# A graph attention kernel: node rows read in runs of 2 KB, and small steps of the first stage moved from VectorE to ScalarE and GpSimd

## The edit

- x is read so that a partition holds four consecutive rows of x (one run of 2 KB in memory) in place of four rows 128 apart (four runs of 512 B). The reordering of nodes into column sets moves from the columns of the transposed tile to the choice of the tile that the evacuation writes.
- The denominator columns of uv: their high part goes to ScalarE (one copy per half), their low part to GpSimd (one subtraction per half).
- The four copies of s1 to one column per block (s1col) go to ScalarE.
- The scaling of the column factors (bscaled) goes to ScalarE, in one instruction.
- The maximum of s2: four reductions over 512 columns and one over four become one reduction over the 64 turned columns; the negated maxima go to GpSimd.
- VectorE's order around the first products changes; the column means come two groups of steps later.

```diff
...
-    x_quarters = x.rearrange("(g m p) f -> g p m f", g=NQ, p=P)
+    x_quarters = x.rearrange("(g i p m) f -> g p i m f", g=NQ, p=P, m=GP)
...
-        x_sb = uv_flat[:, 0:2 * NB * F].bitcast(f32).rearrange("p (m g f) -> p m g f", g=NQ, f=F)
+        x_sb = uv_flat[:, 0:2 * NB * F].bitcast(f32).rearrange("p (i g m f) -> p i g m f", i=XP, g=NQ, f=F)
...
+        hn_t_parts = [t[:, GP * i:GP * (i + 1), :] for t in (hn_t_low, hn_t_high[:, :, :]) for i in range(2)]
...
-                eng.dma_start(x_sb[:, GP * i:GP * (i + 1), g, :], x_quarters[g, :, GP * i:GP * (i + 1), :])\
+                eng.dma_start(x_sb[:, i, g, :, :], x_quarters[g, :, i, :, :])\
...
-        def by_set(group):
-
-            return group.rearrange("f (k g b) -> f k g b", k=NK, g=NQ)
+        def by_set(gr):
+
+            return hn_t_parts[gr // GP].rearrange("f t (k n) -> f k t n", k=NK)[:, gr % GP, :, :]\
+                .rearrange("f t (g b) -> f t g b", g=NQ)
 
         def by_node(bank_):
 
-            return bank_[:, :].rearrange("f (g b k) -> f k g b", g=NQ, k=NK)
+            return bank_[:, :].rearrange("f (g t b) -> f t g b", g=NQ, t=NK)
...
+        def den_columns(h, column):
+
+            sets = slice(NJ // NH * h, NJ // NH * (h + 1))
+            return uv[:, sets, :].rearrange("p j (w c) -> p j w c", c=UW)[:, :, :, column]
+
+        def den_values(h):
+
+            return bexp[:, :, NJ // NH * h:NJ // NH * (h + 1)].rearrange("p w j -> p j w")
...
             pool.wait_ge(s2_step, 1)
             pool.partition_all_reduce(small[:, 1:2], small[:, 0:1], P, RMAX).then_inc(s2max_ready, 1)
+            pool.wait_ge(s2max_ready, 1)
+            pool.tensor_scalar(small[:, 4:5], small[:, 1:2], -1.0, None, ALU.mult).then_inc(s2_step, 1)
+            pool.tensor_scalar(small[:, 5:6], small[:, 1:2], -ALPHA, None, ALU.mult).then_inc(s2_step, 1)
+
+            def den_lows(h):
+
+                pool.wait_ge(den_high, h + 1)
+                pool.tensor_tensor(den_columns(h, R + F), den_values(h), den_columns(h, F), ALU.subtract)\
+                    .then_inc(den_low, 1)
+
             for gr in range(G):
+                if gr % NT == 0:
+                    den_lows(gr // NT)
                 for w in range(1 if gr in LOW_DVE else 2):
                     pool.wait_ge(high_ready, 2 * gr + w + 1)
                     low_part(pool, gr, w).then_inc(low_pool, 1)
...
             act.activation(small[:, 12:13], small[:, 7:8], ACT.Exp)
             s2_rows(3)
-            signs(0, 0, (1,))
+            signs(0, 0, (1, 2))
+
+            def den_highs(h):
+
+                act.wait_ge(bexp_ready, 3)
+                act.activation(den_columns(h, F), den_values(h), ACT.Copy).then_inc(den_high, 1)
+
+            def s1_columns():
+
+                act.wait_ge(s1bias_ready, XP)
+                for s in range(NS):
+                    rows = slice(32 * s, 32 * s + 32)
+                    ins = act.activation(s1col[rows, :], s1bias[rows, :, s], ACT.Copy)
+                ins.then_inc(s1col_ready, 1)
 
             def high_parts(gr):
 
...
             act.activation(bexp[:, 0, :], s2_turned[:, :, 0], ACT.Exp, bias=small[:, 4:5]).then_inc(bexp_ready, 1)
             act.activation(bexp[:, 1, :], s2_turned[:, :, 0], ACT.Exp, bias=small[:, 5:6],
                            scale=ALPHA).then_inc(bexp_ready, 1)
-            signs(0, 0, (2, 3))
+            act.wait_ge(weights_step, 7)
+            act.wait_ge(bexp_ready, 2)
+            act.activation(bscaled[:, :, :], bexp[:, :, :], ACT.Copy, scale=small[:, 8:9]).then_inc(bscaled_ready, 1)
+            signs(0, 0, (3,))
+            act.wait_ge(bscaled_ready, 1)
+            act.activation(bexp[:, :, :], bexp[:, :, :], ACT.Copy, scale=FP16_TOP).then_inc(bexp_ready, 1)
 
             high_parts(0)
+            den_highs(0)
...
             high_parts(7)
+            act.wait_ge(h_mm, G // 2)
+            act.wait_ge(mean_mm, 1)
+            den_highs(1)
+            s1_columns()
             high_parts(8)
...
+                dve.wait_ge(weights_step, 6)
+                dve.tensor_scalar(small[:, 8:9], small[:, 6:7], FP16_TOP, None, ALU.mult).then_inc(weights_step, 1)
...
-            def s2_largest(i):
+            def s2_largest():
+
+                dve.wait_ge(s2_turned_parts, XP)
+                dve.reduce_max(small[:, 0:1], s2_turned[:, :, 0], AX.X).then_inc(s2_step, 1)
+
+            def s2_turn(i):
 
                 dve.wait_ge(s2_copied, i + 1)
-                dve.reduce_max(small[:, 8 + i:9 + i], s2row[:, 512 * i:512 * (i + 1)], AX.X).then_inc(s2_maxima, 1)
-
-            def s2_turn(i):
-
                 if i == 0:
                     wait_normalised(dve, GP - 1)
                 dve.transpose(s2_turned[:, 16 * i:16 * (i + 1), :].rearrange("p (t k) a -> p t k a", k=NK),
                               s2row[:, 512 * i:512 * (i + 1)].rearrange("p (t b k) -> p t k b", b=32, k=NK))\
...
-            def denominators(h):
-
-                sets = slice(NJ // NH * h, NJ // NH * (h + 1))
-                for w in range(2):
-                    dve.tensor_scalar(uv[:, sets, UW * w + F], bexp[:, w, sets], FP16_TOP, None,
-                                      ALU.mult).then_inc(den_ready, 1)
-                dve.wait_ge(den_ready, 4 * h + 2)
-                for w in range(2):
-                    dve.scalar_tensor_tensor(uv[:, sets, UW * w + R + F], bexp[:, w, sets], FP16_TOP,
-                                             uv[:, sets, UW * w + F], ALU.mult, ALU.subtract)\
-                        .then_inc(den_ready, 1)
-
             def constants():
 
 
-                dve.wait_ge(s1bias_ready, XP)
-                for s in range(NS):
-                    rows = slice(32 * s, 32 * s + 32)
-                    ins = dve.tensor_copy(s1col[rows, :], s1bias[rows, :, s])
-                ins.then_inc(s1col_ready, 1)
                 dve.wait_ge(s1col_ready, 1)
+                dve.wait_ge(s2_step, 3)
...
-            s2_largest(0)
             s2_turn(0)
             s1_turn(0)
             evacuate((11,))
             s1_copy(0)
             first_edges(0)
             evacuate((13,))
-            s2_largest(1)
             s2_turn(1)
             evacuate((15,))
+            s2_turn(2)
+            s2_turn(3)
+            s2_largest()
+            s1_turn(1)
             first_edges(1)
-            s2_largest(2)
-            s2_turn(2)
-            s2_largest(3)
-            dve.wait_ge(s2_maxima, XP)
-            dve.reduce_max(small[:, 0:1], small[:, 8:12], AX.X).then_inc(s2_step, 1)
-            s2_turn(3)
-            dve.wait_ge(s2max_ready, 1)
-            dve.tensor_scalar(small[:, 4:5], small[:, 1:2], -1.0, None, ALU.mult).then_inc(s2_step, 1)
-            dve.tensor_scalar(small[:, 5:6], small[:, 1:2], -ALPHA, None, ALU.mult).then_inc(s2_step, 1)
-            s1_turn(1)
-            wait_evacuated(dve, G - 1)
-            dve.reduce_sum(colmean[:, :], colsum[:, :], AX.X).then_inc(mean_step, 1)
-            dve.wait_ge(mean_step, 1)
-            dve.tensor_scalar(colmean_rep, ones[:, :], colmean[:, :], 1.0 / N,
-                              ALU.mult, ALU.mult).then_inc(mean_step, 1)
             s1_copy(1)
-
-
-            dve.wait_ge(bexp_ready, 2)
-            dve.wait_ge(weights_step, 6)
-            for w in range(2):
-                dve.tensor_scalar(bscaled[:, w, :], bexp[:, w, :], small[:, 6:7], FP16_TOP,
-                                  ALU.mult, ALU.mult).then_inc(bscaled_ready, 1)
-            dve.wait_ge(bscaled_ready, 2)
...
+            def column_means():
+
+                wait_evacuated(dve, G - 1)
+                dve.reduce_sum(colmean[:, :], colsum[:, :], AX.X).then_inc(mean_step, 1)
+                dve.wait_ge(mean_step, 1)
+                dve.tensor_scalar(colmean_rep, ones[:, :], colmean[:, :], 1.0 / N,
+                                  ALU.mult, ALU.mult).then_inc(mean_step, 1)
+
+
+            dve.wait_ge(bscaled_ready, 1)
             scaled_factors(0)
+            codes(0, 0)
             s1_turn(2)
-            codes(0, 0)
-            denominators(0)
             low(0)
+            masks(0, 0, first=True)
             scaled_factors(1)
-            masks(0, 0, first=True)
+            column_means()
...
             scaled_factors(7)
-            dve.wait_ge(h_mm, G // 2)
-            denominators(1)
             scaled_factors(8)
             codes(0, 2)
             scaled_factors(9)
...
                 pe.wait_ge(low_pool, lows_pool(gr))
                 pe.wait_ge(low_dve, lows_dve(gr))
                 if gr % NT == 0:
-                    pe.wait_ge(den_ready, 4 * (gr // NT) + 4)
+                    pe.wait_ge(den_low, gr // NT + 1)
                     pe.wait_ge(masks_ready, 2 * (gr // NT) + par + 1)
                 ins = products(par, par, gr)
                 if gr % NT == NT - 1:
```

More of the change, by code:

```diff
@@ L211, in build @@
         rstd_ready = sem("rstd_ready")
-        s2_maxima = sem("s2_maxima")
         s2_turned_parts = sem("s2_turned_parts")
```

(13 more changed lines are left out.)

## What the kernel has to compute

```python
h = jnp.maximum(_layernorm(x, axis=-1), 0.0)       # eps 1e-5, no scale or shift
h = h @ W
s1, s2 = h @ a[:128, 0], h @ a[128:, 0]
e = jax.nn.leaky_relu(s1[:, None] + s2[None, :], negative_slope=0.2)
attention = jax.nn.softmax(jnp.where(adj > 0, e, -9e15), axis=1)
out = x + jax.nn.elu(attention @ h)
```

## Where the time went without the edit

| what | value |
|---|---|
| time, median of 3 runs | 996.28 us (995.88 to 998.19) |
| the profiled execution's own time | 996.89 us |
| its span in the profile | 995.1 us |
| TensorE busy over the span | 953.9 us (96%) |
| VectorE | 882.3 us (89%) |
| ScalarE | 639.0 us (64%) |
| GpSimd | 726.8 us (73%) |
| chain that ended last | PE 88%, DVE 5%, SyncE's queue 3% |

### One profiled run, no edit

The page is one execution under the profiler, slowest core; times in us unless marked ns, Lnnn a source line. Parts: engine busy times, 40 slices in busy tenths (PEclk is TensorE's granted clock), DMA queues, the critical chain, the costliest instruction groups (busy, mean ns, idle before and its releaser), DMA issues.

```text
span 995.1 us, 24325 instructions
## 1 busy us (share of the span) xinstructions
PE 953.9 (96%) x8487; PEld 836.9 (84%) x8611; DVE 882.3 (89%) x1202; ACT 639.0 (64%) x806; POOL 726.8 (73%) x1027
## 2 busy tenths in 40 slices
PE   3787999999999999999999999999999999999997
PEld 2466788888888888888888888888888888888886
DVE  7889998998889888988998888988998889889984
ACT  4775776666667766666667766666667766666670
POOL 4357987768886877778887768778877877778800
PEclk9999999999999999999999999999999999999999
DMA  7445698879977988889788879897988987898820
GB/s 227 174 185 214 215 341 304 296 293 318 341 295 253 346 328 294 293 317 339 283 311 293 319 262 343 296 338 277 337 294 297 329 300 291 313 342 300 296 105 16
DMA packets 98749, 281.43 MB, mean 283 GB/s; under 512 B 48432, under 2 KB 64944, under 8 KB 66992
## 3 DMA queue, kind: packets, MB, share of 16 engines
q0 software_dynamic: 76800, 251.84, 69.3%
q1 hardware_dynamic: 21936, 29.44, 8.4%
HBM read 276.89 MB, written 4.19 MB: 282 GB/s over the span
## 4 chain that ended last, share of the span: by engine, by line
PE 88%; DVE 5%; SPq 3%; issue 1%; DMA 1%; ACT 0%; POOL 0%; DVEq 0%
PE acc_plus L1043 44%; PE acc_minus L1044 44%; SPq L261 2%; SPq L275 1%; DVE edge L721 1%; DVE hn L871 1%; DVE plus L754 1%; DMA raw<-in_adj_dram 1%; DVE code L744 0%; POOL uv L323 0%; DVE edge L734 0%; DVE uv_more L871 0%; DVE scaled_plus L871 0%; DVE s1col L706 0%; DVE uv L665 0%
## 5 line engine op out<-in xcount | busy, mean ns | idle before, releaser
L1043 PE MATMUL acc_plus<-uv,plus 128*128 128x258 f16 x4096 | 904.5, 273 | 10.7 <-POOL uv L323 8.5
L1044 PE MATMUL acc_minus<-uv,minus 128*128 128x258 f16 x4096 | 904.4, 273 | 0.0
L269 POOL DMA_DIRECT2D raw<-in_adj_dram x960 | 665.9, 730 | 172.2 <-DVE edge L734 132.1
L412 ACT ACTIVATE code<-s2row,s_now 128x1024 int8<-128x1024 f32 x480 | 508.7, 1136 | 63.6 <-DVE plus L754 62.7
L1043 PEld LDWEIGHTS acc_plus<-uv,plus 128*128 128x128 fp8e4 x4096 | 401.5, 98 | 61.1 <-POOL uv L323 11.8
L1044 PEld LDWEIGHTS acc_minus<-uv,minus 128*128 128x128 fp8e4 x4096 | 401.4, 98 | 48.6
L734 DVE TENSOR_SCALAR edge<-raw 128x4096 uint8<-128x4096 int32 x124 | 280.4, 2303 | 9.2 <-issue 9.2
L754 DVE STREAM_TRANSPOSE plus<-code 128x1024 uint32<-128x1024 uint32 x128 | 159.3, 1245 | 56.1 <-PE acc_minus L1044 51.2
L744 DVE SCALAR_TENSOR_TENSOR code<-code,edge 128x1024 uint32<-128x1024 uint32 x128 | 156.4, 1222 | 8.0
L442 ACT ACTIVATE hn<-hn 128x256 f32<-128x256 f32 x32 | 13.3, 417 | 206.2 <-DVE hn L798 206.2
L759 DVE TENSOR_SCALAR minus<-plus 128x1024 uint32<-128x1024 uint32 x128 | 91.0, 711 | 4.4
(11 more groups left out here) (113 smaller groups left out, 307.4 us busy)
## 6 DMA issues: line engine op xcount, KB each, us to landing
raw<-in_adj_dram POOLq DMA_DIRECT2D x960, 256.0 KB, 4.5
raw<-in_adj_dram SPq DMA_DIRECT2D x64, 128.0 KB
raw<-in_adj_dram SPq DMA_DIRECT2D x32, 256.0 KB
uv<-in_x_dram SPq DMA_DIRECT2D x16, 256.0 KB, 4.9
hn<-in_x_dram SPq DMA_DIRECT2D x32, 128.0 KB, 3.6
out_dram<-hn SPq DMA_DIRECT2D x32, 128.0 KB, 4.1
w_sb<-in_L_gnn_W_dram SPq DMA_DIRECT2D x1, 64.0 KB, 3.3
a_sb<-in_L_gnn_a_dram SPq DMA_DIRECT2D x2, 0.5 KB, 3.8
```

Of the source, the lines that this page charges most:

```text
L269: eng.dma_start(raw_rows[q][32 * g:32 * g + 32, s, :], adj_view[g, q // 2, 2 * (q % 2) + s, n, :, :, :]).then_inc(landed, 16)
L412: act.activation(code[:, slot, s * CC:(s + 1) * CC], s2row[:, h * CC:(h + 1) * CC], ACT.Sign, bias=bias).then_inc(signs_ready, 1)
L1043: pe.matmul(acc_plus[par][:, 0:2 * R], plus8[slot][:, gr % NT, k, :], uv[:, j, 0:2 * R], **ends)
L1044: ins = pe.matmul(acc_minus[par][:, 0:2 * R], minus8[slot][:, gr % NT, k, :], uv[:, j, UW:UW + 2 * R], **ends)
```

## Forecast, written ahead of the run

VectorE bounds the first stage, TensorE the loop from 115 us; about 8.6 us from four pieces plus 1.5 us for x makes 10.1, less about 1 us for new waits, so about 9 us: 987.3 us, between 984.5 and 991.5.

## Timing with the edit

New time over old: 1.0035, so close to no change.

The changed kernel is slower: 1000.20 us, median of 7 runs (999.57 to 1001.79), against 996.45 us for the kernel before, median of 7 runs as well; the ratio is 1.0035, with a 95% interval of 1.0025 to 1.0045. The profiled span grew from 995.1 to 998.1 us, and all of the 3 us arise in the first stage. VectorE's first addition of the two halves of the products, with which TensorE's loop begins, starts at 114.36 us before and at 117.40 us after; from there to the end it is 880.7 us in both. Each profile is of one execution, so the 3 us are those of two single executions, where the medians differ by 3.75 us.

What follows compares the result with a forecast made beforehand.

Steps and rivals of the forecast that it cites:

- The loop: From 115 us on: TensorE's, busy 873.13 of 880.00 us and left alone, so first-stage gains or losses reach the end whole.
- GpSimd's spare time: First stage, 42.4 to 115 us: VectorE busy 69.29 of 72.60 us; TensorE, ScalarE and GpSimd have 15 to 26 to spare.
- the estimate of 2 us gained before the first scaled factors: Before the first scaled factors: two 0.64 us reductions, factor scaling and a maximum's round trip go or hide, 2 us.
- The terms for the moved steps: First stage, VectorE's path: denominator columns 3.3 and 0.7 us, s1 copies 2.63 us, longer runs of x 1.5 us.
- The four s1 copies: First stage: the four copies leave VectorE's path, gaining 2.63 us.
- the denominator columns: First stage: they leave VectorE's path, about 3.3 us for the second half and 0.7 us for the first.
- the runs of 2 KB: Waits for x, 4.8 us in all: longer runs shorten those after the first tile, 1.5 us of it on the path.
- The strongest way to the other side: End of first stage: GpSimd's low parts, delayed by moved denominators, cost some 3 us beyond VectorE's gain; 999 us; slower 0.02.

## Review

### Why the prediction was wrong

The forecast was 987.3 us, 9 us faster; measured were 1000.2 us, 3.75 us slower (ratio 1.0035). The main cause: the change puts the two negated maxima of s2 on GpSimd, behind its maximum across partitions, and GpSimd stood still for 8.73 us between that maximum and the first of them. The exponentials, the column factors and the first scaled h wait for those negations, so the scaling began at 55.60 us in place of 50.96. Moving those two instructions alone into the kernel before made it 7.9 us slower (1004.53 us); putting them alone back on VectorE in the changed kernel made it 990.01 us, which lies inside the forecast's range of 984.5 to 991.5 us.

Point by point:

- **The loop was read right, GpSimd's spare time was not.** The loop is TensorE's and takes 880.7 us from VectorE's first addition in both kernels; what the first stage gains or loses reaches the end whole. But the forecast counted GpSimd among the engines with 15 to 26 us to spare in the first stage, and 9.59 us of GpSimd's idle time there was the pause shown below.
- **The step that failed is the estimate of 2 us gained before the first scaled factors**, where reductions, the scaling of the factors and "a round trip for the maximum go or hide behind other work". In place of a gain, the first scaled factors came 4.6 us later. The reductions did go, and the maximum came 2.6 us earlier; that includes the share of the longer runs of x, and up to 0.9 us of scatter, since in kernels with nothing changed ahead of it the maximum began between 46.34 and 47.23 us. But the round trip was not looked at as a sequence on GpSimd. The forecast took a step of 0.2 us to cost 0.2 us wherever it stands.
- **The trace of the kernel before held the pause.** These are two neighbouring instructions of GpSimd in its timeline:

```profile
47.23 0.38 POOL L389 PARTITION_ALL_REDUCE small<-small  x1 [11.11 <-DVE small L840]
57.19 3.84 POOL L323 TENSOR_TENSOR uv<-hn,uv 128x512 f16<-128x512 f32 x3 [9.59 <-ACT uv L504]
```

  The idle time is put down to ScalarE, whose high part had ended by 52.9 us, 4.3 us before GpSimd began. Here the named releaser had been done for so long that GpSimd must have waited for something else. The entries of kind MODIFY_POOL_CONFIG between the two instructions point to its own change of configuration, and with the maximum taken off GpSimd the pause was gone: its first step began at 50.28 us in place of 54.68. That the pause cost the kernel before nothing was not run; in the changed kernel with the negations off the path, taking it away gained nothing.
- **The Trainium skill speaks of such a load.** Its page GPSIMD Engine Reference, section Instruction dispatch, puts about 6 us on the first call of a freshly loaded kernel of GpSimd's own code, behind the entry that changes the configuration, without an instruction of its own in the profile. The traces agree on the place and on its being invisible, with 6.78 us ahead of a maximum put at the start of the kernel; on the way back to ordinary instructions they show 8.1 to 10.2 us, and pay it each time, and the measurement decides.
- **The terms for the moved steps were too large.** The four s1 copies, 2.63 us in the trace, were worth 1.3 us when moved alone; the denominator columns, put at 4.0 us, were worth 2.8; the runs of 2 KB, put at 1.5, were worth 1.2. Together 5.2 us where the forecast had 8.1. With the pause off the path the whole change gave 6.6 us, at 990.0 us. If the parts add up, that leaves 1.4 us for the shorter reductions and the scaling of the factors, which were not run alone.
- **Why they were too large** was shown on the copies, and is only argued for the denominator columns: with one wait added to the kernel before, that holds GpSimd back until VectorE's small steps are done, the copies took 0.86 us in place of 2.63. The rest of their length was waiting beside GpSimd's instructions of about 1.2 us each, and part of it went over to the next small steps: with the copies alone moved, one of the three steps behind them grew from 0.20 to 1.16 us, and in the changed kernel the last two of them, for the row factors, grew from 0.20 and 0.19 to 1.17 and 1.20 us. The Trainium skill has the rule in SBUF — State Buffer, section Who interferes with whom: GpSimd and some VectorE instructions share a pair of ports, and whoever comes second waits for the whole of the other's instruction; the trace agrees, the long steps ending within 0.1 us of GpSimd's.
- **The strongest way to the other side, 999 us, came near in time but not in cause.** It had GpSimd's low parts delayed by the moved denominators. But with the denominator columns alone moved the kernel got faster, 993.95 us; in the changed kernel GpSimd did end its low parts 3 us later, because all of them began later. That GpSimd's last low parts can end the stage is true once VectorE gets early: with still more taken off VectorE the kernel took 992.2 us, and with one of those low parts given to VectorE besides 989.1 us.

### What to carry to other kernels

Before a small step is moved to another engine, read what that engine does directly before and after it in its own timeline, and distrust an idle time whose releaser was done long before: what stands in that gap will stand in front of the moved step. A step that is long beside a busy neighbour and short beside an idle one can be worth much less than its length in the trace (here 1.3 of 2.63 us), since the step behind it may take over the wait. When work is taken off the engine that paces a stage, look at who ends within a few microseconds of it: here that was GpSimd, and balancing the last piece was worth 3 us after more unloading had made the kernel no faster. Both together came to 0.9 us over the negations alone, which is within the noise.

### What the runs showed of the hardware that was not expected

In each of the twelve profiled kernels that take the maximum across partitions on GpSimd, GpSimd paused between it and its next ordinary instruction, for 8.10 to 10.23 us, and each time anew (9.36 and 8.86 us where there were two). On the way to the maximum it took 6.78 us where the maximum stood at the start of the kernel. With the negations on VectorE and one low part more there, the maximum came 8.52 us after the entries that change the configuration, and VectorE waited 1.15 us for it; in the other traces the profile puts GpSimd's wait ahead of the maximum down to VectorE's last step for its input.

TensorE idle for 4.2 us just before the last sums of the first stage was paid twice: in the two runs where it happened (GpSimd held back in the kernel before; more small steps taken off VectorE in the changed one) the granted clock was 0.50 within a microsecond of TensorE's new start, and the last sums, which took 5.5 us after GpSimd's last low part at a clock of 1.00, took 7.2 and 8.1 us. So the wait added to GpSimd, which made VectorE's copies 1.8 us shorter, made the kernel 2 us slower: the last sums came 2.2 us later, 0.5 us because the low parts ended later and 1.7 us because the sums behind them took longer.

Such stretches are not the mark of a slow kernel alone. The kernel before had one too, with a clock of 0.50 from 99 to 103 us, and so had the fastest one: there TensorE was idle for 2.29 us before the loop, and from 107.8 to 111.2 us its matmuls took 0.42 us each in place of 0.27.
